# Routing of a mixture-of-experts layer, done for two batches at a time inside the attention loop

## The chip, the cores and the metric

The kernel runs on one core of a Trainium2 chip. The metric is the device time of one execution in microseconds. Before the change it is 1588.41 us (median of three runs, 1583.95 to 1591.16).

## The reference

One transformer layer over x of 32 batches x 256 tokens x 128 features, in float32. A modulation vector per batch scales and shifts two layer norms and gates two additions.

```python
mod = (_silu(L0_c) @ L0_wmod).reshape(32, 6, 1, -1)         # sa, ca, ga, sb, cb, gb
h = _layernorm(x) * (1 + ca) + sa
x = x + ga * attention(h)     # 16 heads of 64; per head and token:
                              # S = a_t * S + k_t v_t ; o_t = q_t S ; a = sigmoid(h W_gate + b_gate)
h = _layernorm(x) * (1 + cb) + sb
logits = h @ router_w.T + routing_bias                      # 8 experts
scores, indices = top_k(sigmoid(logits), 2); scores /= sum(scores)
x = x + gb * (shared_expert(h) + sum over the two experts of score * expert(h))
```

## The kernel before

There are two phases. **Attention** walks over 32 batches; the 16 heads of a batch are worked on in 8 pairs, so there are 256 pairs in a row. The recurrence is turned into a masked product: DVE scans the gates of a pair into running products F and G (lines 1018 and 1022), multiplies them into q and k (1026, 1027), TensorE forms 128 x 128 blocks of scores (1356), DVE copies the diagonal blocks through a causal mask (1043, called the pair copy here), ScalarE (ACT) copies the second head's (725) and GpSimd (POOL) masks that (455), and TensorE multiplies with v (1367) and W_o (1377). **The experts** then take rows, sorted by expert in the DRAM tensor rows_dram, 512 at a time in 39 blocks, and the shared expert 16 steps more.

Between attention and experts stands **routing**: normalise the updated x, scale and shift it to the rows h (token_rows), transpose them to h_tile (also stored to h_all for the shared expert), multiply with the router, take the sigmoid by a power on POOL (logits_exp, line 516), choose the best two experts, weigh them, count with two small matmuls how many earlier tokens went to each expert (ranks, line 1343), make row numbers (places), and scatter each 128 rows by an indirect DMA from POOL (line 526) into rows_dram, which SP has filled with padding rows beforehand. It is done for one batch at a time, woven into the pairs of later batches.

Nothing plans the order at run time: every engine has its own instruction list, written out by hand, and semaphores between them. The list of a batch is the function `body(b, ...)` of each engine, with a loop over pairs p = 0 to 7 in which `if p == ...` puts a step behind a certain pair. A loop runs two batches per turn (`half` 0 and 1), after four batches written out and before two. Within a pair, TensorE first projects the gate input of pair n+2 and q, k of n+1, then makes scores of n, then attends n-1 and adds the output of n-2. DVE makes the products of pair n+1 and then the pair copy of n. POOL makes the gates of n+2 and then the mask of n. So each engine has one or two pairs of lead.

For routing in the kernel before: POOL has h_rows at p 0, logits_exp at p 4, the inverse deviation at p 5 and four scatters at p 7. TensorE has the transposes (line 1280, helper) at p 1 and 2, the router at p 3, the ranks at p 6. DVE has moments and logits at p 3, choose at p 5, places at p 6 and normalising at p 7. Buffers h_tile, token_rows, mod_rows and dest have two halves, one for even and one for odd batches. SP's queue, in order, stores h_tile, loads the next scale and shift rows and fills padding. Expert rows are loaded only when all scatters have landed.

Of the kernel before, what the change touches and what calls it, by code (L numbers as in the profile page):

```python
# [6 lines left out]
B, T, D = 32, 256, 128  # L7
HEADS, DK = 16, 64
P = 128
PAIRS = HEADS * DK // P  # L10
# [8 lines left out]
TOKENS = B * T  # L19
BLOCKS = TOP * TOKENS // STEP + E - 1  # L20
# [12 lines left out]
def block_kernel(nc, x, W_q, W_k, W_v, W_gate, b_gate, W_o, shared_gate, shared_up, shared_down,  # L33
# [11 lines left out]
    with ctx:  # L45
# [37 lines left out]
        h_tile = sb("h_tile", [P, 2, T])  # L83
        token_rows = sb("token_rows", [P, 2, CHUNKS, ROW])
        mod_rows = sb("mod_rows", [P, 2, 2, D])
        pad_row = sb("pad_row", [P, ROW])
# [44 lines left out]
        stats2 = sb("stats2", [P, CHUNKS, 6])  # L131
        mv2 = sb("mv2", [P, CHUNKS, 2])
        veps2 = sb("veps2", [P, CHUNKS])
        rstd2 = sb("rstd2", [P, CHUNKS])
        neg_half = sb("neg_half", [P, CHUNKS])
# [10 lines left out]
        lg = sb("lg", [P, CHUNKS, E])  # L146
        inv_e = sb("inv_e", [P, CHUNKS, E])
        lg_e = sb("lg_e", [P, CHUNKS, E])
        lg_1 = sb("lg_1", [P, CHUNKS, E])
        pr = sb("pr", [P, CHUNKS, E])  # L150
        top = sb("top", [P, CHUNKS, 8])
        top_i = sb("top_i", [P, CHUNKS, 8], u32)
        top_f = sb("top_f", [P, CHUNKS, TOP])
        tsum = sb("tsum", [P, CHUNKS])
        trec = sb("trec", [P, CHUNKS])
        pick = sb("pick", [P, TOP, CHUNKS, E])
        picked = sb("picked", [P, CHUNKS, E], bf16)
        place_e = sb("place_e", [P, CHUNKS, E])
        place_k = sb("place_k", [P, TOP, CHUNKS, E])
        place_f = sb("place_f", [P, TOP, CHUNKS])  # L160
        place_i = sb("place_i", [P, TOP, CHUNKS], i32)
        dest = sb("dest", [P, 2, TOP * CHUNKS], i32)
# [31 lines left out]
        LG, RANK, HT = S[:, 0, 384:400], S[:, 0, 384:408], S[:, 1, 384:512]  # L194
# [37 lines left out]
        s_cr, s_sc = ([sem(f"{n}_{u}") for u in range(2)] for n in ("mod_rows_loaded", "rows_scattered"))  # L232
# [25 lines left out]
        PASS = B // 2  # L258
        AGAIN = B
# [5 lines left out]
        def _(sp):  # L265
# [30 lines left out]
            def pads(rows):  # L296
                return pad_row[:, :].rearrange("p (a c) -> p a c", a=1).broadcast_to([P, rows, ROW])
# [3 lines left out]
            def pad_rows(b):  # L301

                for n in range(CHUNKS):
                    part = regions[:, ds(b * T + n * P, P), :].rearrange("e p c -> p e c")
                    sp.dma_start(part, pads(E)).then_inc(s_fill, 16)
# [8 lines left out]
            sp.wait_ge(s_fill, 32)  # L314
            pad_rows(1)
            for n in range(ST):
                end = regions[:, TOKENS + n * P:TOKENS + (n + 1) * P, :].rearrange("e p c -> p e c")
                sp.dma_start(end, pads(E)).then_inc(s_pads, 16)
            sp.dma_start(rows_dram[SPARE:ROWS, :].rearrange("(p k) c -> p k c", p=P),
                         pads((ROWS - SPARE) // P)).then_inc(s_pads, 16)  # L320

            def store_h(b, u, k):
                sp.wait_ge(s_hc, k * 2)
                if not (isinstance(k, int) and k == 1):
                    sp.wait_ge(s_h2, k * 16 - 16)
                sp.dma_start(h_all[:, ds(b * T, T)], h_tile[:, u, :]).then_inc(s_h2, 16)

            def routed(b, u, last):
                store_h(b, u, b + 1)
                if not last:  # L330
                    load_mod_rows(b + 2, u)
                    sp.wait_ge(s_fill, b * 32 + 64)
                    pad_rows(b + 2)

            routed(0, 0, False)
            routed(1, 1, False)
            with sp.Fori(1, PASS - 1) as i:
                routed(i * 2, 0, False)
                routed(i * 2 + 1, 1, False)
            routed(B - 2, 0, True)  # L340
            routed(B - 1, 1, True)
            for u in range(2):
                sp.wait_ge(s_sc[u], PASS * 64)

            with growing(sp):

                sp.wait_ge(s_xn2, B)
                sp.wait_ge(s_xu, B + 1)
                sp.dma_start(xs[:, :, :], x_tiles).then_inc(s_xr, 16)
                sp.wait_ge(s_pads, 16 * (ST + 1))  # L350
                sp.wait_ge(s_fill, B * 32)
                sp.dma_start(rows_dram.rearrange("(p k) c -> p k c", p=P), pads(ROWS // P)).then_inc(s_refill, 16)
                load_mod_rows(0, 0)
                load_mod_rows(1, 1)

                def routed_again(b, u):
                    store_h(b, u, b + 1 + AGAIN)

                with sp.Fori(0, PASS - 1) as i:
                    for u in range(2):  # L360
                        routed_again(i * 2 + u, u)
                        load_mod_rows(i * 2 + u + 2, u)
                for u in range(2):
                    routed_again(B - 2 + u, u)
                for u in range(2):
                    sp.wait_ge(s_sc[u], PASS * 128)

# [1248 lines left out]
```

## Time and profile before

| | |
|---|---|
| median of the runs | 1588.41 us |
| profiled execution, its own time | 1590.53 us |
| its span | 1588.8 us |
| TensorE busy (PE) | 1335.1 us, 84% |
| VectorE (DVE) | 1160.4 us, 73% |
| GpSimd (POOL) | 918.6 us, 58% |
| ScalarE (ACT) | 810.5 us, 51% |
| mean granted TensorE clock | 0.943 of full speed |

The span runs from the first to the last instruction. Attention ends near 1169 us, the first expert block begins on TensorE at 1218 us. Times of rows are microseconds from the span's start; "PEclk" and "granted clock" are shares of the full TensorE clock, 2.4 GHz, the lower level being half.

### The profile page before, as it was taken

To read this page: it belongs to the slowest core of one execution; us is meant where nothing else is said; L and a number is where in the kernel's file an instruction comes from. 1 tells how busy PE (TensorE), PEld (TensorE's weight loads), DVE (VectorE), ACT (ScalarE), POOL (GpSimd) and SP (SyncE) were. 2 spreads that over 40 slices of the span, in tenths; PEclk is the share of its full clock that TensorE was granted. 3 is DMA by queue.
4 is the path that set the end of the run, shared out by engine and by line. 5 is a ranking of instruction groups with operands and counts; after the bars stand their busy time and mean duration, and the time that the engine had idled before them with its cause. 6 is when DMAs were issued, how large, how long until landed. Compare 5 with 4: busy or idle time off the path is not lost.

```text
span 1588.8 us, 38790 instructions
## 1 busy us (share of the span) xinstructions
PE 1335.1 (84%) x10935; PEld 1097.8 (69%) x10935; DVE 1160.4 (73%) x3456; ACT 810.5 (51%) x2045; POOL 918.6 (58%) x1425
## 2 busy tenths in 40 slices
PE   7998888888888888888888888888853778877787
PEld 5776777777777767777777777677642667666676
DVE  8888888888888788888888887888753434343387
ACT  5665565555565555655555655556521433333332
POOL 3465666566556666665665566666552655655555
PEclk9999999999999999999999999999975999999989
DMA  8961222221212212222211122112222434444254
GB/s 232 177 95 42 42 44 56 53 42 40 40 40 42 45 40 40 43 56 53 42 40 40 40 42 45 40 40 43 42 44 76 130 118 130 133 122 125 57 155 149
DMA packets 150450, 114.21 MB, mean 72 GB/s; under 512 B 10484, under 2 KB 138663, under 8 KB 150400
## 3 DMA queue, kind: packets, MB, share of 16 engines
q1 hardware_dynamic: 141312, 96.68, 27.8%
q0 software_dynamic: 9088, 16.94, 3.2%
q8 instruction: 23, 0.38, 0.1%
q14 instruction: 27, 0.22, 0.1%
HBM read 50.13 MB, written 61.08 MB: 70 GB/s over the span
## 4 chain that ended last, share of the span: by engine, by line
PE 35%; DVE 21%; issue 21%; POOL 10%; SPq 6%; DMA 2%; ACT 2%; POOLq 1%; DVEq 1%; another core or an unknown queue 1%; ACTq 0%
PE head_banks L1356 8%; PE bank L1367 5%; DVE pairs L1018 4%; POOL rows_dram L526 4%; PE bank L1377 4%; DVE pairs L1022 4%; PE bank L1283 3%; PE bank L1285 3%; PE bank L1284 3%; DVE A L1043 3%; SPq L376 2%; DVE pairs L1027 1%; POOL token_rows L507 1%; DVE xn L865 1%; POOL token_rows L509 1%
## 5 line engine op out<-in xcount | busy, mean ns | idle before, releaser
L1018 DVE TENSOR_TENSOR_SCAN pairs<-pairs 128x128 f32<-128x128 f32 x512 | 252.9, 534 | 57.5 <-issue 53.1
L455 POOL TENSOR_SCALAR_AFFINE_SELECT A<-A 128x256 f32<-128x256 f32 x256 | 109.2, 426 | 255.2 <-ACT A L725 255.2
L1283 PE MATMUL bank<-h_hi,big 128*128 128x256 f32 x768 | 244.1, 318 | 3.1 <-DVE h_lo L873 2.9
L623 POOL DMA_INDIRECT y_dram<-pairs,y_row x156 | 156.9, 1006 | 135.8 <-issue 113.8
L1367 PE MATMUL bank<-A,shared 128*64 128x256 f32 (+1 forms) x2048 | 235.0, 353 | 0.0
L1356 PE MATMUL head_banks<-pairs 64*128 64x128 f32 x2048 | 230.7, 303 | 1.6 <-ACT kx L688 1.3
L1022 DVE TENSOR_TENSOR_SCAN pairs<-pairs,cap 128x128 f32<-128x128 f32 x512 | 221.8, 473 | 0.0
L1284 PE MATMUL bank<-h_lo,big 128*128 128x256 f32 x768 | 219.7, 286 | 0.0
L1285 PE MATMUL bank<-h_hi,big 128*128 128x256 f32 x768 | 219.5, 286 | 0.0
L725 ACT ACTIVATE A<-head_banks 128x384 f32<-128x384 f32 x256 | 125.3, 489 | 171.0 <-PE head_banks L1356 170.9
L533 POOL TENSOR_SCALAR pairs<-pairs 128x256 f32<-128x256 f32 x256 | 113.6, 444 | 144.0 <-ACT pairs L662 139.2
L1377 PE MATMUL bank<-wo,shared 128*128 128x128 f32 x1024 | 192.2, 313 | 0.0
L1356 PEld LDWEIGHTS head_banks<-pairs 64*128 64x128 f32 x2048 | 159.3, 190 | 42.8 <-issue 16.8
L1043 DVE COPY_PREDICATED A<-causal,head_banks 128x384 f32<-128x384 int32 x256 | 149.7, 585 | 41.4 <-PE head_banks L1356 39.9
L1367 PEld LDWEIGHTS bank<-A,shared 128*64 128x64 f32 x2048 | 129.1, 141 | 73.2 <-issue 9.3
L1377 PEld LDWEIGHTS bank<-wo,shared 128*128 128x128 f32 x1024 | 141.6, 200 | 46.9 <-issue 46.9
L526 POOL DMA_INDIRECT rows_dram<-token_rows,dest x128 | 131.8, 1030 | 61.6 <-issue 51.4
L676 ACT ACTIVATE shared<-bank 128x256 f32<-128x256 f32 x256 | 98.1, 383 | 115.7 <-PE bank L1367 65.8
L1283 PEld LDWEIGHTS bank<-h_hi,big 128*128 128x128 f32 x768 | 152.4, 198 | 4.6 <-DVE h_lo L873 3.3
L1284 PEld LDWEIGHTS bank<-h_lo,big 128*128 128x128 f32 x768 | 151.6, 197 | 0.0
L1285 PEld LDWEIGHTS bank<-h_hi,big 128*128 128x128 f32 x768 | 149.3, 194 | 0.0
L1026 DVE TENSOR_TENSOR pairs<-bank,pairs 128x256 f32<-128x256 f32 x256 | 108.7, 425 | 54.6 <-PE bank L1285 47.1
(195 smaller groups left out, 2889.2 us busy)
## 6 DMA issues: line engine op xcount, KB each, us to landing
rows_dram<-pad_row SPq DMA_DIRECT2D x68, 520.0 KB, 7.9
pairs<-rows_dram SPq DMA_DIRECT2D x39, 260.0 KB
pairs<-y_dram SPq DMA_DIRECT2D x16, 512.0 KB, 3.9
pairs<-in_L_ffn_gate_w_dram SPq DMA_DIRECT2D x39, 128.0 KB
pairs<-in_L_ffn_up_w_dram SPq DMA_DIRECT2D x39, 128.0 KB
pairs<-in_L_ffn_down_w_dram SPq DMA_DIRECT2D x39, 128.0 KB
mod_rows<-mod_rows_dram SPq DMA_DIRECT2D x32, 128.0 KB, 3.1
h_all<-h_tile SPq DMA_DIRECT2D x32, 128.0 KB, 2.0
```

The costliest lines, as they stand in the source:

```text
L526: g.indirect_dma_start(rows_dram, bass.IndirectOffsetOnAxis(ap=dest[:, u, m:m + 1], axis=0), token_rows[:, u, n, :], None, bounds_check=RO ...
L623: g.indirect_dma_start(y_dram, bass.IndirectOffsetOnAxis(ap=y_row[:, u, n:n + 1], axis=0), y_out[:, u, n, :], None, bounds_check=TOKENS * ...
L725: a.activation(A[:, p % 2, 1, :, :], S[:, 1, 0:3 * P].rearrange("p (c t) -> p c t", c=3), ACT.Copy).then_inc(s_ax, 1)
L1018: v.tensor_tensor_scan(F[:, par, cols], ga_t[:, par, cols], ga_t[:, par, cols], 1.0, ALU.mult, ALU.min)
L1022: ins = v.tensor_tensor_scan(G[:, par, cols], gi_t[:, par, cols], cap[:, :], 1.0, ALU.mult, ALU.min)
L1043: v.copy_predicated(A[:, p % 2, 0, :, :].rearrange("p c t -> p (c t)"), causal[:, :, :].bitcast(i32).rearrange("p c t -> p (c t)"), S[:, 0 ...
L1283: t.matmul(dst, hi, m_hi, start=True, stop=False)
L1284: t.matmul(dst, hi, m_lo, start=False, stop=False)
L1285: return t.matmul(dst, lo, m_hi, start=False, stop=True)
L1356: last = t.matmul(S[:, h, c * P:(c + 1) * P], keys[rows, :], queries[rows, :], start=True, stop=True)
L1367: last = t.matmul(O[h * DK:(h + 1) * DK, k * P:T], v_sb[:, k, vcols], blocks.rearrange("p c t -> p (c t)"), start=(k == 0), stop=(k == CHU ...
L1377: last = t.matmul(Y[:, k * D:(k + 1) * D], oT[:, p % 2, k * P:(k + 1) * P], wo[:, p, :], start=(p == 0 and k == 0), stop=(p == PAIRS - 1), ...
```

## The change

Routing is done once for two batches, a round: there are 16 rounds with 16 pairs each, counted by q = half * 8 + p. All routing tiles hold four tiles of 128 tokens (PT = 4) in place of two. The stages are put behind other pairs, logits_exp is cut into four calls, choose is cut into choose and weigh, and scatters are issued in twos behind four pairs. The rows are made in new_rows; SP copies them to token_rows, ACT writes the first expert's number into that copy, and the scatters read it. Double halves are gone: h_tile, new_rows, token_rows and dest are single, used once per round. The padding is written from a tile of four rows, so each piece is 2080 bytes in place of 520, and one DMA fills 512 rows of every expert in place of 128. The clamp of the row numbers and the tile place_i are left out.

```diff
+PT = 2 * CHUNKS
+ROUNDS = B // 2
-        token_rows = sb("token_rows", [P, 2, CHUNKS, ROW])
+        new_rows = sb("new_rows", [P, PT, ROW])
+        token_rows = sb("token_rows", [P, PT, ROW])
...
 SP
+            def copy_rows(k):
+                alone(s_hr, k * 2)
+                if not (isinstance(k, int) and k == 1):
+                    alone(s_sc, (k - 1) * 16 * TOP * PT)
+                sp.dma_start(token_rows[:, :, :], new_rows[:, :, :]).then_inc(s_yc, 16)
+            def routed(r):
+                store_h(r, r + 1)
+                copy_rows(r + 1)
+                load_round(r + 1)
+                alone(s_fill, r * 16 + 16)
+                pad_rows(r + 1)
+                alone(s_yc, r * 16 + 16)
+                alone(s_h2, r * 16 + 16)
...
 POOL
-            def logits_exp(k):
+            def logits_exp(k, n):
                 alone(s_lg, k)
+                g.tensor_tensor(lg_e[:, n, :], inv_e[:, n, :], lg[:, n, :], ALU.pow).then_inc(s_le, 1)
-            def scatter_rows(u, k, padded, count):
+            def scatter_rows(k, padded, count, parts):
                 alone(padded, count)
-                alone(s_hr, k * 2)
+                alone(s_e0, k)
                 alone(s_dest, k)
+                for m in parts:
+                    g.indirect_dma_start(rows_dram, bass.IndirectOffsetOnAxis(ap=dest[:, m:m + 1], axis=0),
+                                         token_rows[:, m % PT, :], None, ...).then_inc(s_sc, 16)
...
-                    if p == 0 and two:
-                        h_rows(b - 2, i - 1, half, b - 1)
-                    if p == 4 and two:
-                        logits_exp(b - 1)
-                    if p == 5 and one:
-                        inverse_std2(b)
-                    if p == 7 and two:
-                        scatter_rows(half, b - 1, s_fill, b * 32 - 32)
+                    if two and q in (0, 1, 3, 5):
+                        logits_exp(i - 1, (0, 1, 3, 5).index(q))
+                    if one and q == 4:
+                        inverse_std2(i)
+                    if one and q in (7, 8):
+                        h_rows((i - 1) * 2 + q - 7, i - 1, q - 7, i)
+                    if two and q >= 12:
+                        scatter_rows(i - 1, s_fill, i * 16 - 16, (q * 2 - 24, q * 2 - 23))
...
 after the loop, POOL
+            for n in range(PT):
+                logits_exp(ROUNDS - 1, n)
+            update_x(B - 1)
+            inverse_std2(ROUNDS)
+            for u in range(2):
+                h_rows(B - 2 + u, ROUNDS - 1, u, ROUNDS)
+            scatter_rows(ROUNDS - 1, s_fill, ROUNDS * 16 - 16, range(TOP * PT))
+            for n in range(PT):
+                logits_exp(ROUNDS, n)
+            scatter_rows(ROUNDS, s_fill, ROUNDS * 16, range(TOP * PT))
...
 ACT
+            def write_first_expert(k):
+                sc.wait_ge(s_yc, k * 16)
+                sc.wait_ge(s_pick, k)
+                a.activation(token_rows[:, :, D + 1], top_f[:, :, 0], ACT.Copy).then_inc(s_e0, 1)
+                    if one and q in (10, 11, 12, 13):
+                        copy_h(i, q - 10)
+                    if two and q == 10:
+                        write_first_expert(i - 1)
...
 DVE
+            def normalise2(b, u, k):
+                if u == 0:
+                    if not (isinstance(k, int) and k == 1):
+                        alone(s_yc, k * 16 - 16)
+                    alone(s_rs2, k)
...
+                    if one and q == 3:
+                        moments2(b - 1, 1, i)
+                    if one and q in (5, 6):
+                        normalise2((i - 1) * 2 + q - 5, q - 5, i)
+                    if two and q == 7:
+                        choose(i - 1)
+                    if two and q == 9:
+                        weigh(i - 2, i - 1)
+                    if two and q == 11:
+                        places(i - 1)
+                    if q == 13:
+                        moments2(b - 1, 0, i + 1)
+                    if one and q == 15:
+                        logits(i)
...
 DVE, end of places
+                alone(s_e0, k)
+                v.tensor_copy(dest[:, :], place_f[:, :, :].rearrange("p t n -> p (t n)")).then_inc(s_dest, 1)
...
 TensorE
-                    if two and p == 4:
-                        pe.wait_ge(s_lg, b - 1)
-                    if two and p == 7:
-                        pe.wait_ge(s_pos, b - 1)
+                    if two and q == 0:
+                        pe.wait_ge(s_lg, i - 1)
+                    if two and q == 12:
+                        pe.wait_ge(s_pos, i - 1)
-                    if two and p in (1, 2):
-                        h_transposed(half, b - 1, p - 1)
-                    if two and p == 3:
-                        router(half, b - 1)
-                    if two and p == 6:
-                        ranks(b - 1)
+                    if one and q in (10, 11, 12, 13):
+                        h_transposed(i, q - 10)
+                    if one and q == 15:
+                        router(i)
+                    if two and q == 11:
+                        ranks(i - 1)
```

## Rows read from the trace of the kernel before

**Rows 1.** The page, busy us of each engine, share of the span, instructions.
```profile
PE 1335.1 (84%) x10935; PEld 1097.8 (69%) x10935; DVE 1160.4 (73%) x3456; ACT 810.5 (51%) x2045; POOL 918.6 (58%) x1425
```

**Rows 2.** Windows: length, busy us of PE, PEld, DVE, ACT, POOL, clock, DMA.
```profile
48.42:78.85 30.43, 30.09 (x280) 24.32 (x280) 27.17 (x70) 20.81 (x55) 14.65 (x30) 1.00 1.04 169
78.85:111.84 32.99, 31.67 (x298) 25.80 (x297) 29.88 (x94) 21.58 (x58) 18.51 (x35) 1.00 0.79 110
111.84:150.41 38.57, 33.75 (x290) 27.41 (x290) 30.20 (x96) 21.07 (x57) 22.29 (x39) 0.91 0.20 43
150.41:1096.03 945.62, 837.83 (x7490) 680.38 (x7490) 788.26 (x2446) 542.21 (x1457) 579.66 (x989) 0.96 0.22 44
1096.03:1169.15 73.12, 62.29 (x550) 50.51 (x551) 56.09 (x175) 37.99 (x105) 41.13 (x70) 0.93 0.23 45
```

**Rows 3.** Waits, 150.41 to 1096.03: us in total, times, longest.
```profile
PE head_banks L1280 <- POOL token_rows L509: 80.8, 26, 3.1
...
PE head_banks L1343 <- DVE picked L988: 27.0, 26, 1.1
```

**Rows 4.** Windows behind one wait at the transpose, and after.
```profile
484.50:489.60 5.10, 5.03 (x34) 3.99 (x35) 3.29 (x9) 1.94 (x7) 2.58 (x6) 0.67 0.00 0
489.60:500.00 10.40, 10.40 (x101) 8.55 (x101) 8.92 (x24) 7.20 (x19) 5.53 (x12) 1.00 0.65 122
```

**Rows 5.** Timeline of POOL, pair 7 into pair 0: start, length.
```profile
512.31 0.41 POOL L455 TENSOR_SCALAR_AFFINE_SELECT A<-A 128x256 f32<-128x256 f32 x1 [1.33 <-ACT A L725]
...
518.47 0.42 POOL L533 TENSOR_SCALAR pairs<-pairs 128x256 f32<-128x256 f32 x1
...
519.58 0.79 POOL L507 TENSOR_TENSOR token_rows<-token_rows,mod_rows 128x256 f32<-128x256 f32 x1
...
521.43 0.56 POOL L533 TENSOR_SCALAR pairs<-pairs 128x256 f32<-128x256 f32 x1
```

**Rows 6.** Waits of TensorE in batch 2, 78.85 to 111.84.
```profile
PE head_banks L1343 <- DVE picked L988: 1.3, 1, 1.3
```

**Rows 7.** Groups of POOL, 150.41 to 1096.03 (busy, mean ns); then line 526, ns min/median/max.
```profile
L526 POOL DMA_INDIRECT rows_dram<-token_rows,dest x104 | 107.5, 1033 | 41.4 <-issue 41.4
...
L516 POOL TENSOR_TENSOR lg_e<-inv_e,lg 128x16 f32<-128x16 f32 x26 | 75.8, 2915 | 0.0
L550 POOL TENSOR_TENSOR xs<-xs,y_sb 128x256 f32 x26 | 23.8, 915 | 5.2 <-POOL y_sb L547 5.2
...
L499 POOL TENSOR_TENSOR rstd<-veps,neg_half 128x2 f32<-128x2 f32 x26 | 18.7, 719 | 3.9
...
L526 POOL DMA_INDIRECT rows_dram<-token_rows,dest x128: 966/978/1293, 112.7 to 1211.1; - x128
```

**Rows 8.** Timeline of DVE: scans beside h rows, then choose and places.
```profile
518.93 1.73 DVE L1018 TENSOR_TENSOR_SCAN pairs<-pairs 128x128 f32<-128x128 f32 x2 [1.89 <-issue]
...
540.16 0.15 DVE L966 TENSOR_SCALAR lg<-lg_e 128x16 f32<-128x16 f32 x1
...
542.99 0.74 DVE L1018 TENSOR_TENSOR_SCAN pairs<-pairs 128x128 f32<-128x128 f32 x2
...
545.54 0.16 DVE L996 TENSOR_TENSOR place_e<-head_banks,next_row 128x16 f32<-128x16 f32 x1
...
547.10 0.88 DVE L1018 TENSOR_TENSOR_SCAN pairs<-pairs 128x128 f32<-128x128 f32 x2
```

**Rows 9.** DMA issues: count, KB each, median us from issue to landing.
```profile
rows_dram<-pad_row SPq DMA_DIRECT2D x68, 520.0 KB, 7.9
...
rows_dram<-pad_row SPq DMA_DIRECT2D x1, 1820.0 KB, 22.1
```

**Rows 10.** Timelines of DVE, POOL and TensorE between attention and experts.
```profile
1169.15 0.59 DVE L1043 COPY_PREDICATED A<-causal,head_banks 128x384 f32<-128x384 int32 x1 [1.33 <-PE head_banks L1356]
...
1211.11 0.97 POOL L526 DMA_INDIRECT rows_dram<-token_rows,dest  x1 [0.30 <-issue]
...
1218.26 1.08 PE L1280 MATMUL bank<-ident,pairs 128*128 128x128 f32 x4 [13.54 <-DMA pairs<-rows_dram]
```

More of the change, by code:

```diff
@@ new lines, in routed @@
+            def routed(r):
[6 more added lines that the diff above has]
+                alone(s_h2, r * 16 + 16)
+            routed(0)
+            with sp.Fori(1, ROUNDS - 1) as r:
+                routed(r)
+            store_h(ROUNDS - 1, ROUNDS)
+            copy_rows(ROUNDS)
+            sp.wait_ge(s_sc, ROUNDS * 16 * TOP * PT)
@@ L356, in routed_again @@
[L356 to L366, printed above, removed]
-            sp.wait_ge(s_pads, 16 * (ST + 1))
+                sp.wait_ge(s_pads, 32)
@@ new lines, in _, with routed_again @@
+                sp.wait_ge(s_fill, ROUNDS * 16)
+                sp.dma_start(rows_dram.rearrange("(p a k) c -> p a (k c)", p=P, k=PT), pads(ROWS // P // PT)).then_inc(s_refill, 16)
+                load_round(0)
+                sp.wait_ge(s_yc, ROUNDS * 16)
+                sp.wait_ge(s_h2, ROUNDS * 16)
+                def routed_again(r):
+                    store_h(r, r + 1 + AGAIN)
+                    copy_rows(r + 1 + AGAIN)
+                    alone(s_yc, (r + 1 + AGAIN) * 16)
+                    alone(s_h2, (r + 1 + AGAIN) * 16)
@@ L552, in body @@
             def body(b, i, half, last):
[L553 to L554 removed]
+                one = not (isinstance(i, int) and i < 1)
+                two = not (isinstance(i, int) and i < 2)
                 for p in range(PAIRS):
                     n = b * PAIRS + p + 1
+                    q = half * PAIRS + p
                     if not (last and p >= PAIRS - 2):
@@ L966, in choose, with chosen @@
+            def chosen(k, count):
+                alone(s_rt, (k - 1) * 6 + count)
+            def choose(k):
+                alone(s_le, k * PT)
                 v.tensor_scalar(lg_1[:, :, :], lg_e[:, :, :], 1.0, 1.0, ALU.mult, ALU.add).then_inc(s_rt, 1)
-                step(1)
+                chosen(k, 1)
                 v.reciprocal(pr[:, :, :], lg_1[:, :, :]).then_inc(s_rt, 1)
-                step(2)
-                for n in range(CHUNKS):
+                chosen(k, 2)
+                for n in range(PT):
@@ L1029, in body @@
             def body(b, i, half, last):
-                one = not (isinstance(b, int) and b < 1)
-                two = not (isinstance(b, int) and b < 2)
+                one = not (isinstance(i, int) and i < 1)
+                two = not (isinstance(i, int) and i < 2)
                 if not last:
@@ L1465, in _, with routed @@
             pe.wait_ge(s_ax, B * PAIRS + 1)
-            def routed(u, k):
-                for c in range(CHUNKS):
-                    h_transposed(u, k, c)
-                router(u, k)
+            def routed(k):
+                for c in range(PT):
+                    h_transposed(k, c)
+                router(k)
                 ranks(k)
-            routed(0, B - 1)
-            routed(1, B)
+            pe.wait_ge(s_lg, ROUNDS - 1)
+            ranks(ROUNDS - 1)
+            routed(ROUNDS)
             with growing(pe):
```

406 lines of the change are left out of this document (185 added, 221 removed).

## The prediction

> **What bounds the kernel now.** I read the page's busy shares first, then cut the span into windows at the pair copy of each batch's last pair (L1043), then asked who waited for whom, then went through the timelines of POOL, DVE and PE around the longest waits. No engine is full: TensorE shows 84%, DVE 73% [rows 1], and an average over two phases with different limits says little. The change touches the first phase alone, attention, which is 32 batches of 8 pairs and ends at 1169. The expert phase behind it (from 1218, some 370 us) has none of its lines and should keep its length.
>
> The windows are the key [rows 2]. Batch 1, in which nothing is routed yet, takes 30.43 us with TensorE busy for 30.09 of it at clock 1.00: that is TensorE's own pace. Batch 2 has one routing in it except the scatters (those come at the end of its last pair) and takes 32.99. Batch 3 has scatters behind it and takes 38.57 at clock 0.91. Batches 4 to 29 (26 of them) take 945.62 together, 36.37 each, at clock 0.96. So routing costs about 6 us a batch over the bare pace, and it is not routing's work on TensorE, which is a handful of small matmuls.
>
> Two waits and their echo make it up [rows 3]. TensorE stands 3.1 us in every batch at its first transpose of token_rows (80.8 us in 26 times) because POOL has not finished the h rows (L509). It stands 1.04 us at the ranks (27.0 in 26), until DVE has written `picked`. The echo: the first wait drops the granted clock: the 5.10 us after one such wait ran at 0.67, the stretch behind it at 1.00 again [rows 4]. Check: 36.37 less 3.1, less 1.04, less 4% of low clock (1.45) leaves 30.8, close to batch 1.
>
> The origin is on POOL [rows 5]. After the mask of pair 7 (512.31, 0.41 long) POOL issues four scatters, and only at 518.47 makes the gates of the next pair: 5.75 us in one block. Then come gates and mask (1.11 us), then the h rows from 519.58 to 521.43, and TensorE's queue is already at the transpose. The second wait is a chain inside one batch: choose in pair 5, ranks in pair 6. In batch 2 it cost 1.32 us [rows 6].
>
> **The change, part by part.** Routing is done once for two batches (a round of 16 pairs, 16 rounds), and q counts its pairs. Moments and normalising go to q13, q3, q5 and q6, h rows to q7 and q8, transposes to q10 to q13, the router to q15, logits_exp to q0, 1, 3 and 5 of the next round, choose to q7, weigh to q9, ranks and places to q11, scatters by twos to q12 to q15.
>
> TensorE: h rows end at q8 and are wanted at q10, so the 3.1 us and its low clock go. `picked` is ready at q9 and wanted at q11, so the 1.04 goes. Work added: none of weight (4 transposes and 4 router matmuls a round as before, 8 rank matmuls of at most 32 columns for two times 4). What is late next is TensorE itself. A round's cost is bounded by rows: from below 2 x 30.43 = 60.9 (batch 1, no routing), from above 2 x 32.99 = 66.0 (batch 2, with its wait still in). Batch 2 without its wait gives 2 x (32.99 - 1.32) = 63.3. Its other routing steps hid fully in pairs 0 to 5, so I go a little under: **62.8 us a round**.
>
> POOL: pow is priced from two rows [rows 7], 0.72 us for 2 columns and 2.92 for 16, so 0.157 a column and 0.41 fixed. Eight columns take 1.67, and four such calls 6.7 for 5.8 before. rstd2 over 4 columns takes 1.04 for 2 x 0.72. Scatters are as many as before, 128 in all at 1.03 us and 0.3 between. Two of them with the first pause of 0.68 are 3.2 us, so with gates and mask a pair with scatters takes POOL 4.3. TensorE's mean pair is 62.8 / 16 = 3.93. Four such pairs are 17.3 for 15.7: POOL falls 1.6 behind over q12 to q15. q0 has 1.11 + 1.67 and q1 besides that an inverse_std of about 1.1, together 6.7 for 7.9, so it catches up. Gates are made two pairs ahead and masks are wanted one pair later, so I count the 1.6 as absorbed.
>
> DVE: choose took 2.83 us a batch and places 1.56 [rows 8], 8.8 for two batches. Once per round, with max and index for four tiles in place of two but one pick, no id copy and one step less in places, I estimate 4.7. DVE is busy 788.26 / 26 = 30.3 of a 36.4 us batch [rows 2]; less 2.0 it fits under 31.4. Between q7 and q11 it has about 1.7 us more than TensorE's pace, which one pair of lead covers.
>
> New waits. POOL's scatters wait for s_e0 and s_dest, with the gates of the next pair queued behind. DVE's places wait for s_e0, with the scans of q12 behind, and its normalising at q5 for s_yc. ACT waits for s_yc and `picked` at q10, with the next tanh behind. SP waits in copy_rows for the h rows and all scatters before it; behind that stand the loads of mod_rows, wanted at q7. The copy's own time (260 KB, SBUF to SBUF) no row shows. It lies between nothing and the 22.1 us of the 1820 KB pads [rows 9], nearest to the 7.9 us of 520 KB, which I take. It starts when the scatters of q15 have landed (3.3 us at most: the last is issued by 1212.08, TensorE has its rows at 1218.26 [rows 10]) and is wanted at q5, about 20 us later. Covered. Pads go from 68 issues of 520 KB to 17 of 2080 KB, on SP alone, a round ahead: nothing.
>
> Sum over the phase. Rounds 2 to 14: 945.62 - 13 x 62.8 = 129.2 gained. Round 1: 32.99 + 38.57 = 71.6 becomes 62, 9.5 gained. Round 15, whose last pairs project less: 73.1 becomes 60.5, 12.6 gained. Round 0 keeps its length.
>
> The tail gets longer. From the last pair copy (1169.15) to the end of the last scatter (1212.08) it takes 42.9 us [rows 10], holding 12 scatters. After the change POOL has, in one line: two scatters of q15 (3.1), four pows (6.7), update_x (1.8, two passes like L550's 0.92), rstd2 (1.4), two h rows (3.9), eight scatters (10.9), four pows (6.7), eight scatters (10.9), 45.4. Between these it waits for DVE's choose and moments (about 5) and for the last choose, ranks and places (a little over 5). With that the last scatter ends some 55.7 after the pair copy, so **12.8 lost**. The rows for the experts wait for the last scatter in both.
>
> Net: 129.2 + 9.5 + 12.6 - 12.8 = 138.5. The profiled execution took 1590.53 (span 1588.8), 2.1 above the median of 1588.41, within the runs' spread. 1590.5 - 138.5 = **1452**.
>
> One rule of the Trainium skill speaks against spreading scatters over DVE's busy pairs. What the rows show: scatters take 966 to 1293 ns, median 978, and those in the steady stretch, beside DVE's scans, 1033 on average [rows 7]. The Trainium skill, page "SBUF — State Buffer", section "SBUF: two separate sides", says that descriptor generation on GpSimd is locked out while DVE runs a two-port operation, with about 620 ns alone becoming 3100. By that, as an estimate, eight scatters could cost POOL some 16 us a round and the kernel 1676 if nothing covered them. The trace, where scatters already run beside DVE, does not bear that factor out.
>
> **Rivals.** (1) POOL becomes the bound at q12 to q15. For it: 4.3 us against 3.93 a pair. Unabsorbed, 1.6 a round over 14 rounds is 22 us, 1474; with every scatter at its longest, 1293 ns [rows 7], another 0.3 x 8 x 14 = 35 so 1509. Against it: two pairs of lead. Chance 0.20. The lock-out rule of "SBUF — State Buffer" in the Trainium skill would act in this place. (2) DVE becomes the bound at q7 to q11, where choose, moments, weigh and places stand close. Unabsorbed 1.7 a round gives 1476; with the h rows slowing the scans of q7 and q8 (two scans 1.73 beside h rows, 0.74 elsewhere [rows 8]) about 3 more, 1518. Against it: 4.1 us a round leave DVE. Chance 0.13. (3) Slower: the copy chain. One new_rows, one token_rows and one SP queue: scatters of q15 land, the copy runs, s_yc releases normalising at q5, and behind that wait stand all scans. It costs nothing up to 20 us and every microsecond beyond. It decides once 138.5 / 14 = 9.9 a round are lost, that is, at a chain of 30 us: the landing of 3.3, and a copy slower than the 1820 KB pads. At 32 us, 12 beyond the cover, the time is 1452 + 168 = 1620. Against it: 260 KB is a seventh of those pads. Chance 0.05. (4) The waits only move, to s_lg at q0 and s_pos at q12, at the price they have now: within 1% of before, 1585. The rows of batch 2 show s_lg and s_pos free already, so 0.04.
>
> **The numbers.** Forecast 0.58, between the two bounds of a round: 1425 (60.9) and 1497 (66.0), likeliest 1452. Range 1432 to 1502: the low end leaves batch 1's bare pace out as no routing at all is in it, the high end takes most of rivals 1 and 2. Faster by over 0.5% (about what can be told from no change): forecast and rivals 1 and 2, 0.91. Same 0.04 (rival 4), slower 0.05 (rival 3).
>
> **What would show it.** Windows at L1043 every two batches: 62 to 64 us at clock 0.99 or 1.00. No wait of TensorE for token_rows or `picked` in the loop. POOL with two scatters a pair and gates late by under 2 us. DVE without stops before L1018. The last scatter about 56 us after the last pair copy. Wrong would be: rounds above 66, TensorE waiting for the pair copy or the mask in q8 to q15, DVE waiting at q5, a tail beyond 65, or an expert phase of another length.

## The result, and the profile after

Median 1448.83 us (8 runs, 1444.21 to 1452.87) against 1589.47 us (8 runs) for the kernel before: a ratio of 0.9115 [0.9095, 0.9135]. The forecast was 1452. The profiled execution took 1452.55 with a span of 1450.8, which is 138.0 less than before.

The page, in the columns of [rows 1]:

```profile
PE 1298.7 (90%) x10935; PEld 1072.1 (74%) x10935; DVE 1088.6 (75%) x3120; ACT 811.8 (56%) x2061; POOL 930.9 (64%) x1426
```

TensorE has the same 10935 matmuls and is busy for 36 us less; DVE has 336 instructions and 72 us less. The windows, cut at the pair copy (now L1070) of a round's last pair, in the columns of [rows 2] with GB/s at the end: round 1, round 2, rounds 3 to 14 together, round 15.

```profile
79.05:140.59 61.54, 61.34 (x570) 50.12 (x569) 53.52 (x141) 42.12 (x113) 30.53 (x64) 1.00 0.12 43
140.59:203.60 63.01, 61.94 (x580) 50.50 (x580) 55.40 (x167) 41.91 (x114) 43.16 (x74) 1.00 0.05 18
203.60:955.53 751.93, 743.12 (x6914) 605.83 (x6912) 671.00 (x2004) 500.55 (x1357) 543.57 (x913) 1.00 0.16 55
955.53:1016.52 60.99, 60.10 (x568) 48.70 (x566) 52.35 (x154) 38.71 (x107) 43.17 (x71) 1.00 0.17 59
```

A round takes 751.93 / 12 = 62.66, against 2 x 36.37 = 72.74 in [rows 2], and the granted clock is 1.00 instead of 0.96. The 10.08 gained split in two: TensorE's idle time in two batches was (945.62 - 837.83) / 13 = 8.29 and is 8.81 / 12 = 0.73, so 7.56 are waits; its busy time was 837.83 / 13 = 64.45 and is 743.12 / 12 = 61.93 for as many matmuls (576 a round in both), so 2.52 go with the low clock that followed the waits.

The ledger of the span, predicted and measured: rounds 2 to 14 gave 129.2 and 130.7 (945.62 to 814.94), round 1 gave 9.5 and 10.0 (71.56 to 61.54), round 15 gave 12.6 and 12.1 (73.12 to 60.99). The way from the last pair copy to the first expert rows lost 12.8 and 13.8 (49.1 to 62.87). Round 0 (0.2 longer) and the experts (0.9 longer) were put at nothing.

Waits over rounds 3 to 14 (us in total, times, longest), the answer to [rows 3]; the first two are all of TensorE's, the third is DVE's longest:

```profile
PE head_banks L1315 <- DVE A L1070: 6.0, 12, 0.5
PE head_banks L1394 <- DVE A L1070: 2.6, 9, 0.3
...
DVE A L1070 <- PE head_banks L1394: 51.2, 69, 1.7
```

The waits for the h rows and for `picked` are gone. What is left is 8.6 us in 12 rounds, all for DVE's pair copy. The other way DVE waits for TensorE's scores six times as long. So TensorE bounds most of a round, with DVE close behind it.

POOL's timeline behind the mask of q11, the answer to [rows 5]:

```profile
880.42 0.41 POOL L463 TENSOR_SCALAR_AFFINE_SELECT A<-A 128x256 f32<-128x256 f32 x1 [1.05 <-ACT A L744]
881.52 1.11 POOL L534 DMA_INDIRECT rows_dram<-token_rows,dest  x1 [0.69 <-issue]
882.94 1.16 POOL L534 DMA_INDIRECT rows_dram<-token_rows,dest  x1 [0.30 <-ACT pairs L674]
884.12 0.43 POOL L541 TENSOR_SCALAR pairs<-pairs 128x256 f32<-128x256 f32 x1
```

From the mask's end to the gates are 3.3 us instead of 5.75. POOL's groups over rounds 3 to 14, and then from the page the two DMAs the prediction priced (times, KB each, us to landing):

```profile
L534 POOL DMA_INDIRECT rows_dram<-token_rows,dest x96 | 98.4, 1025 | 38.7 <-issue 32.9 <-ACT pairs L674 3.7 <-ACT pairs L675 2.1
...
L526 POOL TENSOR_TENSOR lg_e<-inv_e,lg 128x8 f32<-128x8 f32 x48 | 80.8, 1683 | 0.0
...
L508 POOL TENSOR_TENSOR rstd<-veps,neg_half 128x4 f32<-128x4 f32 x12 | 12.4, 1037 | 1.8
```

```profile
rows_dram<-pad_row SPq DMA_DIRECT2D x17, 2080.0 KB, 8.1
...
token_rows<-new_rows SPq DMA_DIRECT2D x16, 260.0 KB, 2.3
```

DVE between q11 and q12: places, then the split of the next h, then the scans (L1044):

```profile
877.67 0.17 DVE L1024 TENSOR_TENSOR place_e<-head_banks,next_row 128x32 f32<-128x32 f32 x1
...
878.73 0.19 DVE L1036 CAST dest<-place_f 128x8 int32<-128x8 f32 x1
878.83 0.28 DVE L893 CAST h_hi<-h_full 128x256 fp32r<-128x256 f32 x1
879.14 0.50 DVE L895 TENSOR_TENSOR h_lo<-h_full,h_hi 128x256 fp32r<-128x256 f32 x1
879.56 0.73 DVE L1044 TENSOR_TENSOR_SCAN pairs<-pairs 128x128 f32<-128x128 f32 x2
```

Places takes 1.2 us and the split behind it 0.8: two pieces of side work in a row ahead of the products of the next pair. This is the place that e12 changes. The tail, the answer to [rows 10]: last pair copy, the first two scatters of the first group of eight, the first and the last of the second group, first expert rows on TensorE.

```profile
1016.52 0.58 DVE L1070 COPY_PREDICATED A<-causal,head_banks 128x384 f32<-128x384 int32 x1 [3.79 <-remote]
...
1037.85 1.12 POOL L534 DMA_INDIRECT rows_dram<-token_rows,dest  x1 [0.33 <-issue]
...
1042.11 0.99 POOL L534 DMA_INDIRECT rows_dram<-token_rows,dest  x1 [3.13 <-issue]
...
1063.05 1.04 POOL L534 DMA_INDIRECT rows_dram<-token_rows,dest  x1 [5.77 <-DVE dest L1036]
...
1072.03 0.97 POOL L534 DMA_INDIRECT rows_dram<-token_rows,dest  x1 [0.30 <-issue]
...
1079.39 1.09 PE L1315 MATMUL bank<-ident,pairs 128*128 128x128 f32 x4 [18.60 <-DMA pairs<-rows_dram]
```

The last scatter ends 56.5 us after the pair copy, against 42.9.

### The profile page after: what moved, and what is told of

It is laid out like the page before. It is cut to its first block, busy times and chain, and to the rows that moved or that the text cites. A ratio compares the mean times of both kernels' runs of the same rounds, so it can differ in the third digit from the quotient of the medians.

```text
span 1450.8 us, 38072 instructions
## 1 busy us (share of the span) xinstructions
PE 1298.7 (90%) x10935; PEld 1072.1 (74%) x10935; DVE 1088.6 (75%) x3120; ACT 811.8 (56%) x2061; POOL 930.9 (64%) x1426
## 4 chain that ended last, share of the span: by engine, by line
PE 50%; DVE 23%; issue 13%; SPq 7%; DMA 3%; POOL 2%; DVEq 1%; another core or an unknown queue 1%; ACT 0%; POOLq 0%; ACTq 0%
PE head_banks L1394 10%; PE bank L1405 8%; PE bank L1415 6%; DVE pairs L1048 5%; PE bank L1318 5%; PE bank L1319 5%; PE bank L1320 5%; DVE pairs L1044 5%; DVE A L1070 3%; DVE pairs L1053 2%; SPq L384 2%; PE bank L1356 2%; PE bank L1357 2%; PE bank L1358 2%; DVE xn L887 2%
## 5 line engine op out<-in xcount | busy, mean ns | idle before, releaser
L1318 PE MATMUL bank<-h_hi,big 128*128 128x256 f32 x768 | 237.2, 309 | 3.2 <-DVE h_lo L895 2.8
L1044 DVE TENSOR_TENSOR_SCAN pairs<-pairs 128x128 f32<-128x128 f32 x512 | 228.1, 486 | 2.2 <-issue 0.3
L1405 PE MATMUL bank<-A,shared 128*64 128x256 f32 (+1 forms) x2048 | 222.9, 339 | 0.0
L1320 PE MATMUL bank<-h_hi,big 128*128 128x256 f32 x768 | 216.4, 282 | 0.0
L1070 DVE COPY_PREDICATED A<-causal,head_banks 128x384 f32<-128x384 int32 x256 | 150.4, 588 | 71.0 <-PE head_banks L1394 66.6
L541 POOL TENSOR_SCALAR pairs<-pairs 128x256 f32<-128x256 f32 x256 | 118.6, 463 | 105.1 <-ACT pairs L674 102.5
L1415 PE MATMUL bank<-wo,shared 128*128 128x128 f32 x1024 | 182.5, 301 | 0.0
L1405 PEld LDWEIGHTS bank<-A,shared 128*64 128x64 f32 x2048 | 124.2, 136 | 67.9
L1415 PEld LDWEIGHTS bank<-wo,shared 128*128 128x128 f32 x1024 | 133.8, 190 | 43.7 <-issue 43.7
L1318 PEld LDWEIGHTS bank<-h_hi,big 128*128 128x128 f32 x768 | 146.0, 190 | 4.7 <-DVE h_lo L895 3.2
L1319 PEld LDWEIGHTS bank<-h_lo,big 128*128 128x128 f32 x768 | 145.8, 190 | 0.0
L1320 PEld LDWEIGHTS bank<-h_hi,big 128*128 128x128 f32 x768 | 145.4, 189 | 0.0
L674 ACT ACTIVATE pairs<-bank,half_bg 128x256 f32<-128x256 f32 x256 | 120.3, 470 | 22.0 <-PE bank L1320 8.5
```

Source lines behind the costliest of these rows:

```text
L1044: v.tensor_tensor_scan(F[:, par, cols], ga_t[:, par, cols], ga_t[:, par, cols], 1.0, ALU.mult, ALU.min)
L1070: v.copy_predicated(A[:, p % 2, 0, :, :].rearrange("p c t -> p (c t)"), causal[:, :, :].bitcast(i32).rearrange("p c t -> p (c t)"), S[:, 0 ...
L1318: t.matmul(dst, hi, m_hi, start=True, stop=False)
L1319: t.matmul(dst, hi, m_lo, start=False, stop=False)
L1320: return t.matmul(dst, lo, m_hi, start=False, stop=True)
L1405: last = t.matmul(O[h * DK:(h + 1) * DK, k * P:T], v_sb[:, k, vcols], blocks.rearrange("p c t -> p (c t)"), start=(k == 0), stop=(k == CHU ...
```

## The experiments

The theory: TensorE paid for POOL's unbroken block of four scatters and for choose standing one pair ahead of the ranks, and for the low clock behind both; the change shortens the block, gives each chain more lead, and halves DVE's routing work. The rivals differ in which of these was needed, and in what bounds the kernel now. Each kernel is compared by its ratio to the kernel before in the same set of runs on one chip (a "call" in the expectations), because the median of the kernel before was between 1589 and 1603 in the four sets. The changed kernel's own ratio was 0.9115 in one set and 0.9083 in another (e10), so smaller differences of ratio between sets say nothing. Line numbers shift by a few from kernel to kernel. One rival stands untested: no run spreads the scatters, or gives `picked` its lead, in the kernel that routes one batch at a time, so the runs do not show how much of the gain needs routing by rounds.

**e1: another order, in the kernel before.** The h rows move ahead of the four scatters. This also makes POOL's block longer by the h rows, some 1.9 us [rows 5].

```diff
-                    if p == 0 and two:
-                        h_rows(b - 2, i - 1, half, b - 1)
...
+                    if p == 7 and one:
+                        h_rows(b - 1, i if half else i - 1, 1 - half, b)
                     if p == 7 and two:
                         scatter_rows(half, b - 1, s_fill, b * 32 - 32)
```

> The kernel before, still one batch at a time, with one step moved: POOL makes the h rows at pair 7 ahead of the four scatters, not at pair 0 behind them. Theory A (the gain of the change comes from taking two waits, h rows and picked, off TensorE's path): TensorE's wait for the h rows (3.1 us a batch) and its low clock (1.4) go, but POOL's block between the mask of pair 7 and the next gates grows from 5.75 to 7.65 us, some 4 more than the lead allows, of which I expect 2 to 3 a batch to reach TensorE. So 1.5 to 2.5 a batch faster, 1520 to 1550. Rival B (the gain comes from halving routing's instructions on DVE and POOL, none of which this kernel does): no change, 1580 or more.

Measured: 1597.08, ratio 1.0052 [1.0024, 1.008]: nothing gained, against an expectation of 1520 to 1550. The rival's 1580 or more came out. Its waits between 150 and 1096, two of TensorE's and DVE's longest ("issue" means that the profile shows nothing that the engine waited for):

```profile
PE bank L1366 <- POOL A L455: 84.3, 26, 3.4
...
PE head_banks L1342 <- DVE picked L987: 25.8, 25, 1.0
...
DVE pairs L1017 <- issue: 78.3, 21, 3.9
```

The wait at the transpose is gone, and TensorE stands 3.2 us a batch (84.3 / 26) at the attention product instead, for the mask of the next pair. DVE's stops ahead of the scans, where it needs POOL's gates, have grown from 48.9 us in the kernel before to 78.3. So my reading of [rows 3] was too narrow. It fits both kernels that what decides is how long POOL makes no product for the pairs, and not which product comes behind the scatters; as e1 changes the order and the length together, e2 is the test of the length.

**e2: the changed kernel with its eight scatters in one pair.**

```diff
-                    if two and q >= 12:
-                        scatter_rows(i - 1, s_fill, i * 16 - 16, (q * 2 - 24, q * 2 - 23))
+                    if two and q == 12:
+                        scatter_rows(i - 1, s_fill, i * 16 - 16, range(TOP * PT))
```

> The kernel after, with all eight scatters behind q12 in place of two behind each of q12 to q15. POOL then stands 10.9 us (0.68 + 8 x 1.28) between a mask and the next gates. Theory A with the lead of two pairs: some 5 us of it are covered, 5 to 6 reach TensorE and its clock falls for about 2 more, 7 to 8 a round over 14 rounds: 1540 to 1570. Rival B (only the amount of work counts, not where it stands): within 10 us of the kernel after, 1449 to 1459.

Measured: 1550.22, ratio 0.975 [0.9724, 0.9776], as expected. Twelve rounds in one window, and waits of TensorE and DVE between 200 and 1000:

```profile
211.36:1051.28 839.92, 767.98 (x6914) 625.35 (x6913) 672.23 (x2004) 504.02 (x1357) 544.05 (x912) 0.96 0.14 50
```

```profile
PE bank L1405 <- issue: 49.7, 12, 5.4
...
DVE pairs L1044 <- POOL pairs L541: 52.5, 8, 6.6
```

A round takes 70.0, and the clock is back at 0.96. POOL's busy time is that of the changed kernel (544.05 and 543.57). Spreading the eight scatters over four pairs is worth 7.3 us a round. This is not a share of the 138 gained, as the kernel before has two blocks of four scatters in the same time and not one of eight. With the block come a wait of TensorE at the attention product (4.1 a round) and stops of DVE for the gates (up to 6.6 us). The profile names no releaser for TensorE's wait, but one that ended at 554.08 came 0.1 behind the end of POOL's mask.

**e3: choose and weigh together behind q10**, one pair ahead of the ranks.

```diff
-                    if two and q == 7:
+                    if two and q == 10:
                         choose(i - 1)
-                    if two and q == 9:
                         weigh(i - 2, i - 1)
```

> The kernel after, with choose and weigh both behind q10, one pair ahead of the ranks, as in the kernel before, in place of q7 and q9. Theory A: TensorE waits for picked at q11 again; 3.3 us of choose and weigh and 0.7 of normalising stand behind the pair copy, of which about 2 us a round reach TensorE: 1470 to 1490. Rival B: no change, 1449.

Measured: 1472.14, ratio 0.9259 [0.9221, 0.9298], as expected. Twelve rounds, and the wait that returned (200 to 950):

```profile
204.50:971.21 766.71, 743.52 (x6916) 606.53 (x6914) 672.07 (x2005) 498.90 (x1357) 537.34 (x913) 1.00 0.15 54
```

```profile
PE head_banks L1376 <- DVE picked L1016: 16.7, 11, 1.5
```

The wait for `picked` is back with up to 1.5 us (1.4 a round), and a round is 1.2 longer. The lead of four pairs between choose and ranks, in place of one, is worth that.

**e4: less work for TensorE.** The third pass of the gate projection is left out, which takes 1.79 us a round off TensorE's busy time (743.12 to 721.59 in twelve).

```diff
-                three_passes(Z[:, 0:T], w_hi[:, 2, cols], w_lo[:, 2, cols], h_hi[:, rows], h_lo[:, rows]).then_inc(s_z, 1)
+                t.matmul(Z[:, 0:T], w_hi[:, 2, cols], h_hi[:, rows], start=True, stop=False)
+                t.matmul(Z[:, 0:T], w_hi[:, 2, cols], h_lo[:, rows], start=False, stop=True).then_inc(s_z, 1)
```

> The kernel after, with the last of three matmul passes of the gate projection left out (w_lo times h_hi; the gates lose their low part). TensorE has 255 x 0.117 us less to do, 30 us. Theory A, by which TensorE is the bound of the rounds after the change: the whole of it shows, 1419 to 1424. Rival C (DVE or POOL has become the bound, and TensorE is only busy beside it): under 10 us, 1439 or more.

Measured: 1433.1, ratio 0.8996 [0.8975, 0.9017], between the two expectations. Twelve rounds, and waits between 200 and 950:

```profile
198.06:938.51 740.45, 721.59 (x6722) 583.48 (x6720) 681.30 (x2004) 498.13 (x1357) 541.99 (x913) 1.00 0.16 56
```

```profile
PE head_banks L1315 <- DVE A L1070: 9.6, 12, 0.8
PE head_banks L1395 <- DVE A L1070: 6.6, 12, 0.6
```

A round is 61.70, 0.96 less, half of what was taken away. Most of the other half became waits for DVE's pair copy: 16.2 us against 8.6. Round 1, which has less routing in it, gained 1.64. So TensorE bounds most of a round and DVE some pairs of it.

**e5: the heavy steps of DVE behind other pairs** (choose q6, weigh q7, ranks and places q10, first expert q9).

```diff
-                    if two and q == 7:
+                    if two and q == 6:
                         choose(i - 1)
-                    if two and q == 9:
+                    if two and q == 7:
                         weigh(i - 2, i - 1)
-                    if two and q == 11:
+                    if two and q == 10:
                         places(i - 1)
...
```

> The kernel after, with DVE's long routing steps behind pairs in which TensorE has the values to make: choose at q6 (was q7), weigh at q7 (q9), ranks and places at q10 (q11), and the first expert's number at q9. Theory D: what is late after the change is the pair copy of q12, behind places at q11 and split_h at q12 (TensorE stands 0.7 us at q13 and about 2 us a round in all); with more TensorE work beside them 0.5 to 1.0 us a round come back, 1435 to 1442. Rival E: the lag only moves to q8, where moments follow at once: 1445 to 1452.

Measured: 1464.68, ratio 0.9138 [0.91, 0.9175]; the 1435 to 1442 were missed. The rival's 1445 to 1452 were missed too as a time, in a set in which the kernel before took 1602.61; the ratio is not clear of the changed kernel's. Twelve rounds take 63.3 each, and the wait has grown from 8.6 to 18.8:

```profile
204.46:963.98 759.52, 740.77 (x6912) 606.42 (x6910) 685.10 (x2004) 501.06 (x1357) 537.15 (x913) 1.00 0.16 55
```

```profile
PE head_banks L1394 <- DVE A L1070: 18.8, 21, 1.4
```

So nothing was gained, as the rival had it: the lag moved with the work. With e12 this suggests that moving a step gains only where the pair that it leaves is the crowded one and the pair that it goes to is not.

**e6 and e11: another tail** (the same kernel twice). The last round gets its own copy of rows and row numbers, and POOL does the update and the h rows ahead of most of logits_exp, and DVE the moments ahead of choose; ACT and TensorE follow in that order.

```diff
+        last_rows = sb("last_rows", [P, PT, ROW])
+        last_dest = sb("last_dest", [P, TOP * PT], i32)
...
-            for n in range(PT):
-                logits_exp(ROUNDS - 1, n)
             update_x(B - 1)
+            logits_exp(ROUNDS - 1, 0)
             inverse_std2(ROUNDS)
+            logits_exp(ROUNDS - 1, 1)
...
-            scatter_rows(ROUNDS - 1, s_fill, ROUNDS * 16 - 16, range(TOP * PT))
+            logits_exp(ROUNDS - 1, 2)
+            logits_exp(ROUNDS - 1, 3)
+            scatter_rows(ROUNDS - 1, s_fill, ROUNDS * 16 - 16, range(2))
             for n in range(PT):
                 logits_exp(ROUNDS, n)
-            scatter_rows(ROUNDS, s_fill, ROUNDS * 16, range(TOP * PT))
+            scatter_rows(ROUNDS - 1, s_fill, ROUNDS * 16 - 16, range(2, TOP * PT))
+            scatter_rows(ROUNDS, s_fill, ROUNDS * 16, range(TOP * PT), last_rows, last_dest)
```

> The kernel after, with another order behind the loop alone: update_x, moments and h rows ahead of most of logits_exp, two of the eight scatters of the last but one round ahead of the last logits_exp and six behind it, and a second copy of rows and row numbers for the last round, so that the copy no longer waits for the scatters before it. By the rows of the tail (last scatter ends 56.5 us after the last pair copy) POOL's work is 45 us of it, and I expect the end at 49 to 51: 5 to 7 us faster, 1442 to 1444. Rival F: the tail hangs on the chain choose, ranks, places and not on POOL's order: within 2 us of the kernel after.

> The kernel with the reordered tail again, beside the kernel after. Its trace gave 4.4 us in the tail (62.9 to 58.5 from the last pair copy to the first expert rows), so: 3 to 6 us under the kernel after of the same call. Rival: the rest of the earlier difference of ratios (0.0056, 9 us) is the kernel's and not the chip's: 8 us or more under it.

Measured: e6 1450.37, ratio 0.9059 [0.9025, 0.9092], where 1442 to 1444 were expected; e11 1442.27, ratio 0.9064 [0.904, 0.9089], 3.6 under the changed kernel in the same set (e10), as expected, though the two intervals overlap. The tail of e6, whose last pair copy is at 1011.29: last scatter and first expert rows.

```profile
1062.44 0.97 POOL L537 DMA_INDIRECT rows_dram<-last_rows,last_dest  x1 [0.30 <-issue]
...
1069.75 1.09 PE L1321 MATMUL bank<-ident,pairs 128*128 128x128 f32 x4 [20.45 <-DMA pairs<-rows_dram]
```

The last scatter ends at 52.1 instead of 56.5, the expert rows come at 58.5 instead of 62.9. I had expected 49 to 51: the trace shows 4.4 of the lost 13.8 won back by order and one more copy of rows and row numbers, not as much as I thought.

**e8: pads in pieces of 520 bytes again**, in four DMAs a round.

```diff
-                part = regions[:, ds(r * STEP, STEP), :].rearrange("e (p k) c -> p e (k c)", p=P)
-                sp.dma_start(part, pads(E)).then_inc(s_fill, 16)
+                for n in range(ST):
+                    part = regions[:, ds(r * STEP + n * P, P), :].rearrange("e p c -> p e c")
+                    one = pad_row[:, 0:1, :].broadcast_to([P, E, ROW])
+                    sp.dma_start(part, one).then_inc(s_fill, 16)
```

> The kernel after, with the padding written as before in pieces of 520 bytes, four DMAs a round, in place of 2080 bytes in one. By theory A nothing hangs on the padding: within 4 us of the kernel after, 1445 to 1453. Rival G (fewer and larger pieces free the DMA engines, and some of the gain is theirs): slower by 7 us or more, 1456 and up.

Measured: 1457.48, ratio 0.9089 [0.9044, 0.9134]. Twelve rounds:

```profile
202.37:953.81 751.44, 743.03 (x6916) 605.75 (x6914) 673.88 (x2004) 501.83 (x1357) 542.27 (x913) 1.00 0.29 55
```

The DMA share is 0.29 instead of 0.16 for the same bytes, and a round stays at 62.6. So the size of the pieces is worth nothing in time. The time itself is above the 1445 to 1453 expected and reaches the rival's 1456, but the kernel before was slower in this set as well (1602.61); by the ratio it is the changed kernel's.

**e9: DVE's saving given back.** Thirty idle instructions of 64 columns a round, ten each behind choose, weigh and places.

```diff
+                    if two and q in (7, 9, 11):
+                        for k in range(10):
+                            v.tensor_scalar(idle[:, k, :], cap[:, 0:64], 1.0, 1.0, ALU.mult, ALU.add)
```

> The kernel after, with DVE work added that nobody waits for: ten small operations (64 columns, some 0.12 to 0.15 us each) behind choose, weigh and places, 3.6 to 4.5 us a round, about what doing routing once in place of twice has taken off DVE. It prices that part of the change. Theory H (since the reduced tensor work gave back only half, DVE stands about 1 us a round behind TensorE): 2.5 to 3.5 a round show, 1484 to 1498. Rival (DVE is busy 671 of 752 us, so there is room for 6 us a round): 1455 or less.

Measured: 1518.93, ratio 0.949 [0.9442, 0.9538], slower than expected. Ten of them on DVE's timeline, twelve rounds, and TensorE's three longest waits in these rounds:

```profile
520.34 1.35 DVE L1089 TENSOR_SCALAR idle<-cap 128x64 f32<-128x64 f32 x10
```

```profile
207.36:1017.16 809.80, 748.89 (x6916) 609.92 (x6914) 724.87 (x2364) 501.29 (x1357) 539.95 (x913) 0.99 0.15 52
```

```profile
PE head_banks L1398 <- DVE A L1071: 35.7, 36, 1.7
PE head_banks L1319 <- DVE A L1071: 15.5, 12, 1.6
PE bank L1319 <- DVE xn L888: 9.7, 9, 1.1
```

Three times ten take some 4.3 us (1.35 to 1.51 each) and a round grows by 4.8, to 67.5. TensorE now waits 60.9 / 12 = 5.1 a round for DVE. Nothing of the addition was hidden: between q7 and q12 DVE has no slack, though in the changed kernel it is busy for only 671.00 of 751.93. That the DVE work which the change saves is worth as much is argued from this and not shown, as that work stood behind other pairs before. Nor do the prices add up to the gain: 7.3 of e2, 1.2 of e3 and 4.8 of e9 are more than the 10.08.

**e10: the changed kernel again**, beside e11 and e12.

> The kernel after, unchanged, run beside the next two on the same chip, because two medians of one kernel on different chips have stood 0.8% apart. All theories: the ratio to before stays in 0.910 to 0.914.

Measured: 1445.89, ratio 0.9083 [0.9058, 0.9108], just under the 0.910 to 0.914 expected.

**e12: the tail of e6, and the split of the next h one pair later.** It takes the two instructions from behind places (q11, seen in DVE's timeline above).

```diff
-                    if p == 4 and not last:
+                    if p == 5 and not last:
                         split_h((1 - half) * T, b + 2)
```

> The kernel with the reordered tail, and split_h behind pair 5 of a batch in place of pair 4. Theory D, second form: TensorE's 0.67 us at q13 comes from places (q11) and split_h (q12) in neighbouring pairs with little TensorE work; with split_h one pair nearer to the value pairs the pair copy of q12 is 0.66 us earlier and 0.5 to 0.9 us a round come back, 7 to 12 us under the kernel with the reordered tail. Rival E: as in the kernel with choose at q6, the wait moves on (to the gate projection at q14, which needs split_h's result, or to q14's scores): within 3 us of it, or above.

Measured: **1431.9**, ratio 0.8991 [0.8962, 0.902], 10.4 under e11, as expected, and 14.0 under e10, all in one set. Twelve rounds, and DVE's longest wait in them:

```profile
201.99:941.93 739.94, 739.67 (x6920) 604.01 (x6914) 680.81 (x2005) 496.14 (x1357) 533.25 (x913) 1.00 0.16 56
```

```profile
DVE A L1076 <- PE head_banks L1400: 30.7, 40, 1.4
```

A round is 61.66 and TensorE is busy in all of it; the view lists no wait of TensorE in this stretch. This version is faster than both kernels, and in these rounds no wait of TensorE is left that another order could remove.

## Why the prediction came out, step by step

**The round, 62.8.** Measured 62.66, at clock 1.00 as foreseen. The two bounds held, but "work added: none of weight" was wrong: TensorE's own work in a round of routing is 61.93 against 2 x 30.09 = 60.18 in batch 1 [rows 2], so routing costs TensorE 1.75 a round. The row of batch 2 had hinted at it, with 31.67 busy. e12, with TensorE full at 61.66, gives a floor nearer than 60.9. The last step, from 63.3 "a little under" to 62.8, had no row behind it. The 63.3 is twice batch 2's busy time (2 x 31.67), in a window of 298 matmuls where the later batches have 288 on average. The measured round is 61.93 of work and 0.73 of waits; that 62.8 came so near to their sum is in part luck.

**The wait of 3.1 and its low clock.** Gone, as said. But the reason given, that h rows end at q8 and are wanted at q10, is only half of it. e1 moved the h rows and gained nothing, and e2, with the h rows where the change puts them, lost 7.3 a round. The length of POOL's block is what counts in e2, and the prediction named the block as origin but then priced the wait by one victim.

**The wait of 1.04.** Gone. e3 put choose one pair ahead of the ranks and it came back with 1.5.

**POOL.** The power with 8 columns was put at 1.67 and took 1.68, that with 4 at 1.04 and took 1.04, scatters at 1.03 and took 1.025. The 1.6 us of delay put over q12 to q15 were absorbed: TensorE's list has no wait for POOL. The 96 scatters of rounds 3 to 14 took 1025 ns on average, beside DVE's scans and products. The Trainium skill, page "SBUF — State Buffer", section "SBUF: two separate sides", has a DMA issued from GpSimd grow from about 620 ns to 3100 while DVE runs a two-port operation. No growth of that size shows here; whether any of DVE's operations beside the scatters was a two-port one, no run shows.

**DVE: the step that was mis-sized.** Choose, weigh and places were estimated at 4.7 and took about 4.3. The excess of 1.7 between q7 and q11 "which one pair of lead covers" is where it failed: the lead does not cover all of it. 0.5 us stay at L1315 in every round (6.0 in 12), most of what e4 did not gain went into waits for the same pair copy, and in e9 an addition of 4.3 cost 4.8. The error was to count places as the end of the crowded stretch: the split of h stands right behind it and counts too, and with the split one pair later (e12) the wait is gone. One of the signs of being wrong that the prediction names did show, TensorE waiting for the pair copy between q8 and q15. It did no harm to the forecast, since 0.73 of idle time was within what the 62.8 allowed.

**The copy.** Taken as 7.9 us, measured 2.3. The pair copy of q15, SP's issue of the copy and the normalising at q5 of the next round, from two timelines:

```profile
892.84 0.59 DVE L1070 COPY_PREDICATED A<-causal,head_banks 128x384 f32<-128x384 int32 x1 [1.60 <-PE head_banks L1394]
...
916.64 0.59 DVE L976 TENSOR_SCALAR new_rows<-xs,mv,rstd 128x128 f32 x2
```

```profile
898.06 0.47 SPq L334 DMA_DIRECT2D token_rows<-new_rows  x1
```

The 3.3 put for the landing of the scatters does not follow from the two rows that it cites, which are 6.2 apart; SP, which waits for the scatters, issued the copy 5.2 behind the pair copy. With 2.3 to land the copy is there at 900.4, 7.6 behind the pair copy, and is wanted 23.8 behind it: 16 are left, and the chain of 30 from which rival 3 decides is far off.

**Pads.** Put at nothing, and in e8 a round stays at 62.6.

**The tail, 12.8.** Measured 13.8. The last scatter was put at 55.7 and ended at 56.5. POOL's sum lacked a stand of 3.13 us between the first two scatters written out behind the loop (the row at 1042.11); the other terms together came out 2.3 lower than put (56.5 - 3.13 against 55.7), so that the miss stayed small in part by luck.

**The whole.** 138.5 was put and the profiled executions differ by 138.0, in part because errors cancel: rounds 1 to 14 gave 2.0 more than put, and round 15, the tail and the two parts put at nothing took 2.5 away.

**The rivals.** POOL as the bound (1): not so, but in e2, without the spreading, TensorE waits behind POOL's block. DVE as the bound (2): not in the total, but it is the second limit: TensorE waits 0.72 a round for it, and 5.1 with the 4.3 us of work added in e9. The copy chain (3): no. Waits that only move (4): not in the changed kernel; it is what happened in e1 and e5.

## What to carry to other kernels

When engines pass products to each other pair by pair, look for the longest stretch in which one of them makes none, and cut that stretch into pieces; reordering around it, as in e1, only moved the wait. Count as crowded every instruction between two products of the engine, also those that belong to another task: here two instructions of a split, moved by one pair, gave 10 us. Slack is local: an engine that is busy for 89% of a round had none in the pairs that mattered, and adding known work there, as in e9, measures it.

## What the runs showed of the hardware

POOL stood 3.1 us ("issue") behind the first scatter of the written-out tail: 3.13 in the changed kernel (the row at 1042.11), 3.14 in e11, whose order there is another. Between two scatters in a row the gap is otherwise 0.30, and the kernel before has no such stand among the twelve scatters of its tail. No run separates a cause, so it stays open.

Pads of 2080-byte pieces moved 2080 KB in 8.1 us, those of 520-byte pieces 520 KB in 7.9 us [rows 9]: four times the bytes in about the same time. With the small pieces in the changed kernel (e8) the DMA share of twelve rounds was 0.29 in place of 0.16.
